# VectorE in place of GpSimd in the front of a convolution and LoRA-MLP kernel, five raw weight buffers, and kernel strips laid out in pairs of heads and fetched in one transfer each

## The chip, the cores and the metric

One Trainium2 chip, eight cores, one program. Each core takes 16 of the 128 batch rows and works alone: nothing is exchanged. The time is the device time of the slowest core, in microseconds (us), as a median of runs.

## What is computed

```
x = x + S4(x)      # per head h (32): y = causal convolution of x with K[h], length 512, + D[h]*x, masked by length
  dtA = A*dt;  K[h,l] = 2 Re sum_n Ct[h,n] exp(dtA[h,n] * l),  Ct = C (exp(dtA)-1)/A      # 64 states n
x = x + MLP(x)     # gate, up: 512 -> 1376, down: 1376 -> 512, each + 0.5 * B[idx](A[idx] x), rank 16
  act = silu(gate) * up;  out = down(act)
```

Here `idx` chooses one of 16 LoRA adapters for each batch row. A core has 16 x 32 = 512 tokens of width 512.

## The kernel before

All matmuls of size are in f16 with each operand split in a high and a low half (x = hi + lo), three passes each: hi·hi, lo·hi, hi·lo. ScalarE (ACT) writes the high half, VectorE (DVE) the low one. The program is written out by hand in one block for each engine, with semaphores between them. Each engine runs its list in the order in which it stands there, so a wait holds all that is behind it.

**The parameters.** VectorE computes exp, angles and coefficients for all 32 heads in small operations on the tile `chain` (128 x 32 or 64 elements). The last ones are `two_sums` (L531, L535), which give `coef_p` and `coef_q`.

**The convolution kernels K** are made in four groups of 8 heads. The 512 lags are split as 32 a + c: K is the matmul of a factor over 16 values of a and one over 32 values of c. For group i there are, in order: `angles(i)` (GpSimd, L1235), `phases(i)` (VectorE: `turn`, `fraction`, `size`, L481 to L490), `sines(i)` (ScalarE, L773 to L777), `exponents(i)` (GpSimd, L1231), `decays(i)` (ScalarE, L781), `factors(i)` (VectorE, L547 to L553), `second_factor(i)` (GpSimd, L1251), `kernel_sum(i)` (TensorE, eight small f32 matmuls, L903), then `kernel_high(i)` (ScalarE, L785) and `kernel_low(i)` (VectorE, L558). `kernel_store` (L353) writes both halves to `kd` in HBM; `strip_load` (L358) reads them back so that partition p holds the kernel shifted by p lags. Of such strips the convolution takes its stationary operands: `conv(g)`, 64 matmuls at L936.

**The data of the convolution.** `xr` is x, reversed within chunks of 64. It is loaded to 64 partitions in four pieces into the tile `stage`; ScalarE writes its high half (`xr_high`, L752) and a scaled copy (`xr_scaled`, L759), GpSimd the low half (`xr_low`, L1257; the last one on VectorE, L579), and VectorE copies both to the other 64 partitions (`xr_copy`, L573), so that one matmul takes the high and the low half of K at once.

**After conv(g)**: `conv_low` (ScalarE, L835), `conv_add` (VectorE, L631 to L639), `x1_high` (ScalarE, L840), `x1_low` (VectorE, L644). The last two give the f16 halves of group g that gate and up take.

**Weights** come in 18 pieces (`w_load`, L1134) into `NRAW` = 3 raw f32 buffers and are split by `w_high` (L769) and `w_low` (L600); a buffer is loaded again when its `w_low` is done. The LoRA matrices B are gathered into the tile `wd`, split into `stage` (`b_high` L822, 128 x 2752; `b_low` L605), and copied by 20 transfers of 32 rows into `bp` (`pair_b`, L1173), the last four copies by VectorE (`pair_b_low`, L613). As `stage` also holds `xr`, `b_high(0)` waits for the last `xr_low`. The rows of A are gathered, turned by TensorE (`turn_a`, L999) and split (`a_high` L828, `a_low` L619).

**TensorE's order** is: kernel_sum(0), 28 matmuls on zeros (L911), turn_a(0), kernel_sum(1 to 3), conv(0), turn_a(1), conv(1), gate and up of group 0 for two blocks (48 matmuls of 128 columns, L968), conv(2), the same of group 1, conv(3), then a run of 168 such matmuls that begins with group 2 (`early_gate_up`, L968), the LoRA down projection (L1024), 24 and 24 matmuls of block 3 with the first `lora_up` (L984), and then `gate_up(4)` and all that follows. The start of `gate_up(4)` (24 matmuls of 512 columns, L953) is a place that all cores pass; behind it they do the same work up to the end.

**SyncE's queue (SP)** issues, in this order: parameters, four pieces of xr, w_load(0), x_load(0), x_load(1), kernel_store(0), w_load(1), the strips of groups 0 to 2, x_load(2), the strips of group 3 (after conv(0), whose buffer they take, and kernel_store(3)), w_load(2), x_load(3), w_load(3), eight pair transfers, w_load(4), twelve pair transfers, the remaining w_loads, the output. Stores 1 to 3 of K are issued by ScalarE.

## Time and profile before

| | |
|---|---|
| median of 3 runs (lowest, highest) | 176.76 us (176.49, 176.79) |
| the profiled execution, its own time | 177.32 us |
| its span on the slowest core (core 3) | 175.0 us |
| spans of the eight cores | 168.4, 174.6, 172.6, 175.0, 171.0, 170.4, 170.2, 175.0 us |
| busy time: TensorE, VectorE, ScalarE, GpSimd | 137.8, 104.8, 67.5, 29.3 us |
| mean share of the 16 DMA engines on the SP queue | 49.0% |

A view of the chain of waits follows the work back from the last instruction; each of its rows has a start, a length and what ran or was waited for. "issue" there is time in which the engine waited for nothing that the profile shows. The profiled execution took 2.32 us more than the span of its slowest core, and 0.56 us more than the median of the runs.

### The profile page before, as it was taken

The numbers are of one execution on the slowest core, as the hardware profiler recorded it, in microseconds if no ns is written. First come the engines' busy times: TensorE is split into PE (matmuls) and PEld (weight loads), VectorE is DVE, ScalarE is ACT, GpSimd is POOL, SyncE is SP. The second block draws the span as 40 slices with busy tenths as digits, with TensorE's granted clock in tenths as the row PEclk, the third lists the DMA queues.
The fourth block names the chain that finished last, engine by engine and source line by source line (L and its number), as shares of the span: only waits on it lengthen the run. The fifth ranks groups of instructions, "written<-read, shape, count | busy, mean of one in ns | idle before, by whom it ended". The sixth has DMA issues, their size and how long they took to land.

```text
span 175.0 us, 3419 instructions; the slowest of 8 cores (168.4 to 175.0 us)
## 1 busy us (share of the span) xinstructions
PE 137.8 (79%) x1449; PEld 101.7 (58%) x1449; DVE 104.8 (60%) x195; ACT 67.5 (39%) x101; POOL 29.3 (17%) x33
## 2 busy tenths in 40 slices
PE   0000086399499899397999998999999999999994
PEld 0000086298499799396565456474656944554993
DVE  3798989894977859805847657755598300030400
ACT  3168463854358233024464556643674200010000
POOL 2697817240000000000284000000000000000000
PEclk9999999957999999789999999999999999999999
DMA  3999979829999999999589955751000000000230
GB/s 70 194 277 372 291 252 183 192 53 221 214 194 216 307 165 203 208 218 204 166 248 281 316 187 161 233 194 36 24 4 0 0 4 0 0 0 0 76 137 30
DMA packets 7502, 26.83 MB, mean 153 GB/s; under 512 B 1336, under 2 KB 1984, under 8 KB 6720
## 3 DMA queue, kind: packets, MB, share of 16 engines
q1 hardware_dynamic: 6160, 20.25, 49.0%
q0 software_dynamic: 1184, 6.32, 10.1%
q8 instruction: 11, 0.18, 0.5%
q10 hardware_dynamic: 144, 0.05, 0.2%
q14 instruction: 3, 0.02, 0.1%
HBM read 21.97 MB, written 1.13 MB: 132 GB/s over the span
## 4 chain that ended last, share of the span: by engine, by line
PE 52%; DMA 19%; DVE 16%; ACT 5%; issue 5%; SPq 1%; ACTq 0%; DVEq 0%
PE ps L1082 16%; PE ps L953 14%; PE ps L968 7%; DMA early<-kd 6%; DMA kd<-khl 5%; DMA wraw<-wall 5%; PE ps L1052 3%; PE ps L1071 3%; PE ps L936 2%; DMA ints_sb<-ints 2%; DVE chain L449 2%; PE ps L984 2%; DVE bp L548 2%; DVE bp L547 2%; PE ps L1090 2%
## 5 line engine op out<-in xcount | busy, mean ns | idle before, releaser
L953 PE MATMUL ps<-xs,wgu 128*128 128x512 f16 (+1 forms) x192 | 43.1, 379 | 0.0
L953 PEld LDWEIGHTS ps<-xs,wgu 128*128 128x128 f16 (+1 forms) x192 | 18.9, 101 | 19.8
L1082 PE MATMUL ps<-early,wd 128*128 128x512 f16 (+3 forms) x165 | 29.6, 336 | 0.0
L903 PE MATMUL ps<-bp 128*16 128x32 f32 x64 | 3.3, 218 | 26.5 <-DVE bp L553 26.5
L1082 PEld LDWEIGHTS ps<-early,wd 128*128 128x128 f16 (+1 forms) x165 | 15.9, 98 | 11.4
L968 PE MATMUL ps<-xs,wgu 128*128 128x128 f16 x288 | 18.3, 227 | 3.8 <-issue 3.8
L968 PEld LDWEIGHTS ps<-xs,wgu 128*128 128x128 f16 x288 | 17.5, 103 | 4.1 <-issue 4.1
L903 PEld LDWEIGHTS ps<-bp 128*16 128x16 f32 x64 | 2.8, 113 | 26.9 <-DVE bp L553 26.9
L936 PE MATMUL ps<-early 128*128 128x128 f16 (+1 forms) x192 | 13.1, 236 | 3.6 <-DMA early<-kd 3.6
L936 PEld LDWEIGHTS ps<-early 128*128 128x128 f16 x192 | 12.9, 159 | 4.0 <-issue 4.0
L769 ACT ACTIVATE wgu<-wraw 128x1024 f16<-128x1024 f32 (+1 forms) x11 | 11.3, 1026 | 9.1 <-PE ps L968 7.7
L600 DVE SCALAR_TENSOR_TENSOR wgu<-wraw,wgu 128x1024 f16<-128x1024 f32 (+1 forms) x11 | 13.2, 1200 | 2.5 <-ACT wgu L769 2.2
L675 DVE SCALAR_TENSOR_TENSOR tf<-ps,small_sb 128x512 f32<-128x512 f32 x2 | 1.4, 692 | 22.1 <-PE ps L1071 15.4
L717 DVE TENSOR_TENSOR early<-early 128x512 f16<-128x512 f32 (+1 forms) x11 | 7.6, 692 | 7.7 <-ACT early L878 7.0
L878 ACT ACTIVATE early<-early 128x512 f16<-128x512 f32 (+1 forms) x11 | 6.9, 630 | 13.4 <-DVE early L714 12.0
L714 DVE SCALAR_TENSOR_TENSOR early<-ps,early 128x512 f32<-128x512 f32 (+1 forms) x11 | 7.5, 686 | 7.4 <-ACT early L875 7.4
L733 DVE SCALAR_TENSOR_TENSOR xs<-ps,x 128x512 f32<-128x512 f32 (+1 forms) x5 | 2.9, 585 | 13.8 <-PE ps L1090 13.8
L875 ACT ACTIVATE early<-ps 128x512 f32<-128x512 f32 (+1 forms) x11 | 6.4, 585 | 10.9 <-PE ps L984 10.9
L1217 POOL DMA_INDIRECT stage<-ad_tab,idx x2 | 2.2, 1121 | 49.9 <-DVE bp L613 49.6
L984 PEld LDWEIGHTS ps<-tm,bp 96*128 96x128 f16 (+1 forms) x176 | 6.8, 100 | 2.3
L1257 POOL TENSOR_TENSOR early<-stage,early 64x1024 f16<-64x1024 f32 x3 | 6.9, 2286 | 1.5 <-ACT stage L759 1.5
L892 ACT ACTIVATE th<-tf 128x512 f16<-128x512 f32 x1 | 0.6, 629 | 16.8 <-DVE tf L675 16.8
(131 smaller groups left out, 217.2 us busy)
## 6 DMA issues: line engine op xcount, KB each, us to landing
wraw<-wall SPq DMA_DIRECT2D x15, 512.0 KB, 8.8
early<-kd SPq DMA_DIRECT2D x6, 576.0 KB, 8.7
bp<-stage SPq DMA_DIRECT2D x20, 172.0 KB, 10.7
ad_hl<-kd SPq DMA_DIRECT2D x2, 576.0 KB, 12.4
stage<-xr SPq DMA_DIRECT2D x4, 256.0 KB, 8.8
x<-xa SPq DMA_DIRECT2D x4, 256.0 KB, 13.7
y<-xs SPq DMA_DIRECT2D x3, 256.0 KB, 2.8
wraw<-wall SPq DMA_DIRECT2D x1, 384.0 KB
```

Source lines behind the costliest of these rows:

```text
L600: v.scalar_tensor_tensor(lo, raw_view(i), S_W, hi, ALU.mult, ALU.subtract).then_inc(s_wl, 1)
L714: v.scalar_tensor_tensor(af[rows, m % 2], ps[rows, BANKS[m % len(BANKS)][1], :], S_ACT / G_SCALE, sg[rows, m % 2], ALU.mult, ALU.mult).the ...
L717: v.tensor_tensor(act[rows, m, 1], af[rows, m % 2], act[rows, m, 0], ALU.subtract).then_inc(s_actl, 1)
L769: s.activation(hi, raw_view(i), ACT.Copy, scale=S_W).then_inc(s_wh, 1)
L875: s.activation(sg[rows, m % 2], ps[rows, BANKS[m % len(BANKS)][0], :], ACT.Silu, scale=1 / G_SCALE).then_inc(s_sg, 1)
L878: s.activation(act[rows, m, 0], af[rows, m % 2], ACT.Copy).then_inc(s_acth, 1)
L936: last = mm(y[:, k0:, hh % HQ], t, xr_hl[:, :, h, xc].rearrange("p e (k b) -> p k e b", b=NB), start=first, stop=final, skip_group_check=True)
L953: last = mm(o, wgu[:, m % NGU, we, c:c + f], xs_k[xe][:, :, k], start=(k == 0 and we == 0 and xe == 0), stop=False)
L968: last = mm(o, wgu[:, m, we, c:c + P], xs_k[xe][:, 2 * hg:2 * hg + 2, k], start=(hg == 0 and k == 0 and we == 0 and xe == 0), stop=False, ...
L984: last = mm(o, bp[0:96, j, g, m * P:m * P + f], tm[0:96, g, j].rearrange("p (h b) -> p h b", b=2), start=False, stop=(j == NPAIR - 1), ski ...
L1082: mm(ps[:, bank or DOWN_BANK[k], cols], wd[0:kf, we, w], act[0:kf, m, ae, cols], start=(m == 0 and we == 0 and ae == 0), stop=False)
L1257: g.tensor_tensor(xr_l[0:CHUNK, q * HG:(q + 1) * HG].rearrange("p h n -> p (h n)"), raw, xr_h[0:CHUNK, q * HG:(q + 1) * HG].rearrange("p h ...
```

## The change

Seven edits, on all engines:

1. **GpSimd keeps only its gathers** (A's now ahead of B's). `angles` and `exponents` (one operation of 128 x 1536 for all groups) and `second_factors` go to VectorE, `xr_low` too.
2. **xr is loaded to 128 partitions**, each row twice. The two copies take the place of `xr_scaled` and `xr_copy`, which are gone. `xr_high` and `xr_low` now cover 128 partitions.
3. **K is kept in pairs of heads**: in `kd` and in the strips two heads stand next to each other inside a lag, where there were eight. `kernel_store` writes rows of 128 bytes, formerly 512.
4. **One strip transfer for each group**, to 128 partitions (partition 2c + e for shift c and half e), in rows of 2304 bytes; formerly two transfers to 64 partitions with rows of 9216 bytes.
5. **Five raw weight buffers**: the fourth is the tile `chain`, the fifth a new tile that holds K's halves earlier on.
6. **ScalarE's order**: `xr_high(0)` comes after the decays, `a_high` ahead of `conv_low(0)`, `xr_high(2)` and `(3)` and `w_high(1)` between the convolutions' steps, and both `b_high` ahead of `conv_low(2)`.
7. **SP's order**: xr in pieces between the other loads; the strips of groups 0 and 1 ahead of w_load(1). On TensorE turn_a(1) moves ahead of kernel_sum(3).

```diff
-            for i in range(1, NHG):
-                kernel_sum(i)
+            kernel_sum(1)
+            kernel_sum(2)
+            turn_a(1)
+            kernel_sum(3)
             conv(0)
-            turn_a(1)
...
         def strip_load(eng, g):
+            src = bass.AP(kd.tensor, g * 2 * KZ * HG,
+                          [[HI, CHUNK], [KZ * HG, 2], [KZ * HI, HO], [1, STRIP * HI]])
+            eng.dma_start(strips[g], src).then_inc(s_strip[g], 16)
...
-NRAW, NGU = 3, 4
+NRAW, NGU = 5, 4
+        raw_bufs = [wraw[:, 0], wraw[:, 1], wraw[:, 2], chain[:, 0:WP], khl_raw[:, :]]
...
+                op(f"angles{i}", tt(theta[i], bc(t_im[:, i * HG:(i + 1) * HG], NE),
+                                    lags.unsqueeze(1).to_broadcast([P, HG, NE]), ALU.mult))
+            op("exponents", tt(mag_all, bc(d_re, NE), lags.unsqueeze(1).to_broadcast([P, NH, NE]), ALU.mult))
+                op(f"second_factors{i}", tt(fac2[i], mag[i][:, :, FAC2], sin_t[i][:, :, FAC2], ALU.mult))
...
             factors(0)
             phases(1)
             kernel_low(0)
+            factors(1)
             phases(2)
-            xr_copy(0)
-            factors(1)
+            kernel_low(1)
+            xr_low(0)
+            factors(2)
             phases(3)
-            kernel_low(1)
-            factors(2)
+            kernel_low(2)
             factors(3)
-            kernel_low(2)
-            xr_copy(1)
+            xr_low(1)
...
+            a_low(0)
+            kernel_low(3)
+            a_low(1)
             w_low(0)
-            kernel_low(3)
-            xr_low(3)
-            a_low(0)
             conv_add(0)
-            xr_copy(2)
-            a_low(1)
             x1_low(0)
             w_low(1)
+            xr_low(2)
             conv_add(1)
-            xr_copy(3)
             x1_low(1)
+            xr_low(3)
             b_low(0, 0)
             conv_add(2)
             b_low(0, 1)
```

How the lists change at three places follows. First VectorE, from the factors of group 0 to the first low half of K (L547, L562: factors; L481, L494: turn; L558, L574: kernel_low). Before:

```order
L547 TENSOR_TENSOR bp<-chain,bp 128x128 [waits vector_step,trig_ready]
L548 TENSOR_TENSOR bp<-chain,bp 128x128
L551 TENSOR_TENSOR bp<-bp 128x128 [waits vector_step,decays_ready]
L553 TENSOR_TENSOR bp<-bp 128x128 [waits vector_step]
L481 TENSOR_SCALAR bp<-bp 128x8x16 [waits angles_ready]
L482 TENSOR_SCALAR bp<-bp,small_sb 128x8x32
L486 SCALAR_TENSOR_TENSOR bp<-bp 128x384 [waits vector_step]
L490 SCALAR_TENSOR_TENSOR bp<-bp 128x8x16 [waits vector_step]
L558 SCALAR_TENSOR_TENSOR khl<-ps,khl 16x256 [waits kernel_high]
```

And of the change:

```order
L562 TENSOR_TENSOR bp<-chain,bp 128x128 [waits vector_step,trig_ready]
L563 TENSOR_TENSOR bp<-chain,bp 128x128
L566 TENSOR_TENSOR bp<-bp 128x128 [waits vector_step,decays_ready]
L567 TENSOR_TENSOR bp<-bp 128x256
L569 TENSOR_TENSOR bp<-bp 128x128 [waits vector_step]
L489 TENSOR_TENSOR bp<-chain,small_sb 128x384 [waits vector_step]
L494 TENSOR_SCALAR bp<-bp 128x8x16 [waits vector_step]
L495 TENSOR_SCALAR bp<-bp,small_sb 128x8x32
L499 SCALAR_TENSOR_TENSOR bp<-bp 128x384 [waits vector_step]
L503 SCALAR_TENSOR_TENSOR bp<-bp 128x8x16 [waits vector_step]
L574 SCALAR_TENSOR_TENSOR khl_raw<-ps,khl_raw 16x256 [waits kernel_high]
```

Two operations more stand in each group, the second factors (128x256) and the angles (128x384).

Second, ScalarE from the last store of K to conv_low of group 2 (L835, L831: conv_low; L840, L836: x1_high; L828: a_high; L822, L824: b_high; L758: xr_high; L769: w_high). Before:

```order
L353 DMA kd<-khl 16x2x256 [waits kernel_low]
L835 ACTIVATE tm<-ps 128x512 [waits conv_done]
L828 ACTIVATE a_hl<-ps 128x2x256 [waits a_turned]
L828 ACTIVATE a_hl<-ps 128x2x256
L840 ACTIVATE xs<-x 128x512 [waits x1_ready]
L835 ACTIVATE tm<-ps 128x512 [waits conv_parts_summed,conv_done,xr_low]
L822 ACTIVATE stage<-wd 128x2752 [waits b_in0,last_xr_low]
L840 ACTIVATE xs<-x 128x512 [waits x1_ready]
L822 ACTIVATE stage<-wd 128x2752 [waits b_in1]
L835 ACTIVATE tm<-ps 128x512 [waits conv_parts_summed,conv_done]
```

And of the change:

```order
L361 DMA kd<-khl_raw 16x8x64 [waits kernel_low]
L831 ACTIVATE tm<-ps 128x512 [waits conv_done]
L836 ACTIVATE xs<-x 128x512 [waits x1_ready]
L769 ACTIVATE wgu<-wraw 128x1024 [waits w_in1]
L758 ACTIVATE early<-stage 128x1024 [waits xr_in2]
L831 ACTIVATE tm<-ps 128x512 [waits conv_parts_summed,conv_done]
L836 ACTIVATE xs<-x 128x512 [waits x1_ready]
L758 ACTIVATE early<-stage 128x1024 [waits xr_in3]
L824 ACTIVATE stage<-wd 128x2752 [waits b_in0,xr_low]
L824 ACTIVATE stage<-wd 128x2752 [waits b_in1]
L831 ACTIVATE tm<-ps 128x512 [waits conv_parts_summed,conv_done]
```

The halves of A have left this stretch, two `xr_high` and a `w_high` have come into it, and the two `b_high` stand next to each other behind the last xr.

Third, SP's queue from the first store of K to the last strips (L361: kernel_store; L1144: x_load; L367: strip_load; L1130: w_load; L1134: xr_load), in the change:

```order
L361 DMA kd<-khl_raw 16x8x64 [waits kernel_low]
L1144 DMA x<-xa 128x512
L367 DMA early<-kd 128x4x1152 [waits kernel_stored0,kernel_zeros_stored]
L367 DMA early<-kd 128x4x1152 [waits kernel_stored1]
L1130 DMA wraw<-wall 128x1024
L1134 DMA stage<-xr 128x1024
L1144 DMA x<-xa 128x512
L367 DMA ad_hl<-kd 128x4x1152 [waits kernel_stored2]
L1134 DMA stage<-xr 128x1024
L1144 DMA x<-xa 128x512
L367 DMA early<-kd 128x4x1152 [waits conv_done,kernel_stored3]
```

Four strip transfers stand where there were eight, and the third and fourth piece of xr are behind strips.

## Rows read from the trace of the kernel before

**Rows 1.** Cores: span from first to last instruction, mean granted TensorE clock.
```profile
core 0: 168.4 us, clock 0.970
```

**Rows 2.** Chain of waits of core 0: start, length (us), what ran.
```profile
58.57 3.89 PE ps L936 x64
62.46 9.39 PE ps L968 x168
...
83.61 5.18 PE ps L953 x24
```

**Rows 3.** Chain of waits of core 3, from the last strips on.
```profile
49.00 11.08 DMA early<-kd
...
70.45 2.70 issue
73.15 4.64 PE ps L968 x57
```

**Rows 4.** Chain of waits of core 7, from the pair transfers on.
```profile
71.12 17.49 DMA bp<-stage
...
90.86 5.18 PE ps L953 x24
```

**Rows 5.** Groups of core 3 by form: count | busy us, mean ns | idle before.
```profile
L446 DVE TENSOR_SCALAR chain<-chain 128x32 f32<-128x32 f32 x1 | 0.8, 809 | 0.0
L449 DVE SCALAR_TENSOR_TENSOR chain<-chain 128x32 f32<-128x32 f32 x5 | 3.4, 684 | 0.0
L531 DVE TENSOR_TENSOR chain<-chain 128x128 f32<-128x128 f32 x2 | 1.1, 542 | 0.1
L535 DVE TENSOR_TENSOR chain<-chain 128x64 f32<-128x64 f32 x2 | 1.0, 478 | 0.1
L639 DVE TENSOR_TENSOR x<-x,tf 128x512 f32<-128x512 f32 x4 | 2.8, 692 | 0.1
L600 DVE SCALAR_TENSOR_TENSOR wgu<-wraw,wgu 128x1024 f16<-128x1024 f32 x10 | 12.2, 1224 | 2.5 <-ACT wgu L769 2.2 <-issue 0.3
L605 DVE SCALAR_TENSOR_TENSOR stage<-wd,stage 128x1376 f16<-128x1376 f32 x4 | 6.3, 1584 | 0.0
L769 ACT ACTIVATE wgu<-wraw 128x1024 f16<-128x1024 f32 x10 | 10.5, 1046 | 9.1 <-PE ps L968 7.7 <-DMA wraw<-wall 1.4
L840 ACT ACTIVATE xs<-x 128x512 f16<-128x512 f32 x4 | 2.5, 631 | 6.1 <-DVE x L639 6.1
L822 ACT ACTIVATE stage<-wd 128x2752 f16<-128x2752 f32 x2 | 5.0, 2490 | 0.0
```

**Rows 6.** Timeline of core 3: start, length, engine, line, tiles.
```profile
11.28 0.91 DVE L482 TENSOR_SCALAR bp<-bp,small_sb 128x256 f32<-128x256 f32 x1
...
18.71 0.75 DVE L547 TENSOR_TENSOR bp<-chain,bp 128x128 f32<-128x128 f32 x1
19.27 2.16 POOL L1257 TENSOR_TENSOR early<-stage,early 64x1024 f16<-64x1024 f32 x1
19.38 2.20 DVE L548 TENSOR_TENSOR bp<-chain,bp 128x128 f32<-128x128 f32 x1
...
22.01 0.29 DVE L553 TENSOR_TENSOR bp<-bp 128x128 f32<-128x128 f32 x1
...
33.85 0.28 DVE L548 TENSOR_TENSOR bp<-chain,bp 128x128 f32<-128x128 f32 x1
...
36.36 5.01 PE L936 MATMUL ps<-early 128*128 128x128 f16 x64 [0.27 <-DMA early<-kd]
```

**Rows 7.** Core 3, DMA issues: KB, median us from issue to landing; and a window.
```profile
early<-kd SPq DMA_DIRECT2D x6, 576.0 KB, 8.7
kd<-khl ACTq DMA_DIRECT2D x3, 16.0 KB, 4.1
kd<-khl SPq DMA_DIRECT2D x1, 16.0 KB, 2.0
...
45.00:50.00 5.00, 4.00 (x66) 4.03 (x67) 4.61 (x7) 0.63 (x1) 0.00 (x0) 1.00 0.97 206
```

More of the change, by code:

```diff
@@ L50 @@
 HQ = HG // 2
+HI = 2
+HO = HG // HI
 XCOL = KL * NB
@@ L250, in build @@
         s_strip = [sem(f"strips_in{i}") for i in range(NHG)]
-        s_xrh, s_xrs, s_xrc = [sem(n) for n in ("xr_high", "xr_scaled", "xr_copied")]
-        s_xrl, s_xrd = sem("xr_low"), sem("last_xr_low")
+        s_xrh, s_xrl = sem("xr_high"), sem("xr_low")
         s_y, s_ym, s_x1, s_xh, s_xl = [sem(n) for n in ("conv_done", "conv_masked", "x1_ready", "x1_high", "x1_low")]
@@ L495, in _ @@
             decay_step()
+            angles(0)
             after("s1")
@@ L556, in kernel_low @@
                 dve.wait_ge(s_kh, i + 1)
-                hi, lo = [khl[:, i, e].rearrange("a c h -> a (c h)") for e in range(2)]
+                hi, lo = [khl[:, i, e].rearrange("a h c -> a (h c)") for e in range(2)]
                 v.scalar_tensor_tensor(lo, ps[0:CA, K_BANK[i], 0:HG * CC], S_K, hi, ALU.mult,
@@ L561, in phases @@
             def phases(i):
+                angles(i)
                 turn(i)
@@ L779, in decays @@
             def decays(i):
-                act_e.wait_ge(s_mag, i + 1)
+                act_e.wait_ge(s_v, V["exponents"])
                 s.activation(mag[i], mag[i], ACT.Exp).then_inc(s_exp, 1)
@@ L784, in kernel_high, with a_high @@
                 act_e.wait_ge(s_k, i + 1)
-                s.activation(khl[:, i, 0].rearrange("a c h -> a (c h)"), ps[0:CA, K_BANK[i], 0:HG * CC], ACT.Copy,
+                s.activation(khl[:, i, 0].rearrange("a h c -> a (h c)"), ps[0:CA, K_BANK[i], 0:HG * CC], ACT.Copy,
                              scale=S_K).then_inc(s_kh, 1)
+            def a_high(i):
+                act_e.wait_ge(s_at, i + 1)
+                for half in range(2):
+                    s.activation(a_part(0, i, half), turned_a(i, half), ACT.Copy, scale=S_W).then_inc(s_ah, 1)
             act_e.wait_ge(s_zero, 1)
             s.activation(warm[:, 0:1], zrow[0:NH, 0:1], ACT.Sin)
-            xr_high(0)
-            xr_scaled(0)
-            xr_high(1)
             act_e.wait_ge(s_v, V["turn_step"])
@@ L799, in _ @@
             s.activation(warm[:, 1:2], zrow[0:NH, 0:1], ACT.Sin)
+            xr_high(0)
+            sines(1)
             kernel_high(0)
-            xr_scaled(1)
-            sines(1)
-            xr_high(2)
             sines(2)
             kernel_high(1)
-            sines(3)
+            xr_high(1)
             act_e.wait_ge(s_kl, 2)
             kernel_store(s, 1)
-            xr_high(3)
-            xr_scaled(2)
+            sines(3)
             kernel_high(2)
-            w_high(0)
+            a_high(0)
             act_e.wait_ge(s_kl, 3)
             kernel_store(s, 2)
+            a_high(1)
             kernel_high(3)
-            w_high(1)
+            w_high(0)
             act_e.wait_ge(s_kl, 4)
@@ L822, in b_high @@
                 s.activation(b_dense[:, i, 0], b_raw[i], ACT.Copy, scale=S_W).then_inc(s_bh, 1)
-            def a_high(i):
-                act_e.wait_ge(s_at, i + 1)
-                for half in range(2):
-                    s.activation(a_part(0, i, half), turned_a(i, half), ACT.Copy, scale=S_W).then_inc(s_ah, 1)
             def conv_low(g):
@@ L842, in _ @@
             conv_low(0)
-            for i in range(2):
-                a_high(i)
             x1_high(0)
-            act_e.wait_ge(s_xrl, NHG - 1)
+            w_high(1)
+            xr_high(2)
             conv_low(1)
-            act_e.wait_ge(s_xrd, 1)
+            x1_high(1)
+            xr_high(3)
+            act_e.wait_ge(s_xrl, NHG)
             b_high(0)
-            x1_high(1)
             b_high(1)
@@ L919, in conv @@
             def conv(g, heads=range(HG)):
[L920 removed]
+                pe.wait_ge(s_xrl, g + 1)
                 if g == 1:
@@ L1161, in _ @@
             sp.wait_ge(s_y, 1)
-            for e in range(2):
-                strip_load(sp, NHG - 1, e)
+            strip_load(sp, NHG - 1)
             w_load(2)
```

128 lines of the change are left out of this document (45 added, 83 removed).

## The prediction

> **What bounds the kernel now.** I read the spans of the cores first. Core 0 needs 168.4 us [rows 1] and the slowest two, 3 and 7, 175.0, for the same work. The chains of waits tell why. All cores pass one place, the start of gate_up(4), called G here. Core 0 passes it at 83.6 and core 7 at 90.9 [rows 2, 4]; from there to the end core 0 takes 168.4 − 83.6 = 84.8 us and core 7 takes 175.0 − 90.9 = 84.1. So the tail is TensorE's own work, the same everywhere, and the change can win or lose only ahead of G (about 84.4 us stand behind it).
>
> Three things set G. In core 0 TensorE goes from conv(3) at 58.57 without a gap into the run of 168 matmuls at 62.46, and is at G 21.15 us later [rows 2]. In core 3 the last strips, asked for at 49.0, take 11.08 us; later TensorE stands still for 2.70 us with nothing to wait for, and the 57 matmuls behind that take 4.64 us instead of the 3.19 that 57/168 of core 0's 9.39 would be [rows 2, 3]: after the gap its clock was low. In core 7 the pair transfers of B land 17.49 us after the last issue, and G comes 2.25 us behind their landing, at 90.86 [rows 4].
>
> **The change part by part.** All times are from a core's start.
>
> *VectorE up to factors(0).* Now they end at 22.30 [rows 6]. While GpSimd works on tensors (its L1257 at 19.27 to 21.43), VectorE's small operations are slow: L548 takes 2.20 us there and 0.28 later [rows 6]. Taken away with GpSimd's arithmetic: the five L449 take 3.4 where five of 0.19 would be 0.95, so 2.45; L446 0.81 − 0.19 = 0.62; the two L531 1.1 − 0.6 = 0.5; the two L535 1.0 − 0.5 = 0.5 [rows 5]; L482 0.91 − 0.35 = 0.56, L547 0.75 − 0.28 = 0.47, L548 1.92 [rows 6]. Sum 7.0. (The 0.19 and 0.35 are estimates from L548's undisturbed 0.28.) Added: angles(0), 384 wide, 0.5, and exponents, 1536 wide, 1.8 (both by L639's 0.69 for 512 and L600's 1.22 for 1024 [rows 5]), second factors 0.3. Sum 2.6. factors(0) then end at 22.3 − 7.0 + 2.6 = **17.9**.
>
> *Up to conv(0).* Before, VectorE had idle time here and GpSimd ran beside it; now VectorE is the thread. A group costs it angles 0.5, turn to size 1.4, factors with second factors 1.5 and kernel_low 0.4. From 17.9: phases(1) 19.8; kernel_low(0) waits for ScalarE's sines(1) and kernel_high(0), ready at 20.8, done 21.2; factors(1) 22.7, phases(2) 24.6. kernel_sum(1) stands behind 28 warm-up matmuls and turn_a(0) on TensorE (18.9 to 24.9), so kernel_low(1) runs at 26.0 to 26.4. xr_low(0) 1.2, 27.6; factors(2) 29.1; phases(3) 31.0; wait for sines(3) and kernel_high(2) 1.1, kernel_low(2) 32.5; factors(3) 34.0; kernel_sum(3) 1.2: conv(0) starts at **35.2**, now at 36.36 [rows 6]. So of 4.4 us won by 17.9, some 3 are spent again on the moved work and on xr_low.
>
> *From conv(0) to the run of 168.* conv(0) takes 5.01 now [rows 6]; I take 4.8, end at 40.0. Then ScalarE and VectorE hand to each other without slack, each piece priced by its row [rows 5]: conv_low 0.7 (as L840, 0.63, with its wake-up), conv_add 2.2 (three passes as L639), x1_high 0.7, w_high(1) 1.05, w_low(1) 1.2, xr_low(2) 1.2 (as L600; x1_low(0) lies inside), conv_add(1) 2.2, x1_high(1) 0.7, xr_high(3) 1.05 (as L769), xr_low(3) 1.2, both b_high 5.0 (L822, 2.49 each), conv_low(2) 0.6, conv_add(2) 2.2, b_low(0,1) 1.55 (L605), x1_low(2) 0.7. Sum 22.05: group 2 is ready at **62.1** and the run of 168 starts, against 62.46 in core 0 [rows 2]. TensorE needs only conv(1 to 3) and 96 matmuls between 40 and 62 (some 17 us with conv(0)'s successors at 3.9 and 2.7 each), so it idles about 4 us ahead of the run. G = 62.1 + 21.15 = **83.3**, on each core whose transfers are in time.
>
> *Transfers.* The cover of all this is that strips come in time. Strips now move at 206 GB/s with the DMA engines at 0.97 [rows 7], 1.18 MB in 5.7 us. Issued at about 24, 31 and 38 (a store of K lands 2.0 to 4.1 us after issue [rows 7], more behind strips), they land near 30, 37 and 46; the fourth xr piece near 48, needed by xr_high(3) at 49.9; the last strips near 54, needed by conv(3) at about 57 at the latest. For a strip transfer of the new form, both ends: nothing better than a weight load's rate (3.5 us), nothing worse than the same time for each row as now. A present row of 9216 bytes moves in at most three packets, 384 for a group; 512 rows at their time give 7.9 us. I take 5.7, the same bytes at the same rate. The stores' rows of 128 bytes I price at nothing: conv(0) has 5 us of slack over its strips; twice 2.0 us would still be covered.
>
> A page of the Trainium skill, SBUF — State Buffer, Door 1: The DMA port swizzle, says that a transfer to partitions 0 to 63 reaches half of the ports and gets about half the rate of one to all 128; the trace agrees with its slow side, 206 GB/s. By that rule a strip transfer would take 3.5 us, and the sum would stay as it is, for nothing on the path waits for strips then; it lowers the chance of the first rival.
>
> *Five raw buffers.* w_load(5) and (6) are issued behind the pair transfers in either case, so nothing moves ahead of G. Behind G, later loads are asked for two pieces earlier. The tails of rows 1, 2 and 4 show no more than 0.7 us of difference, so it is priced 0 (ends: +0.3 from transfers in each other's way, −0.7).
>
> *What the slowest core has on top.* 83.3 is no core's promise. The idle 4 us ahead of the run invite the low clock that core 3 shows after its gap (1.45 us [rows 2, 3]); and gaps as its 2.70 us depend on busy DMA engines, which will still be busy with B's pairs from 57 on. From 0.2 (none) to 5 (both gaps, both clocks); I take 1.2 + 2.7 = 3.9, core 3's size, because the worst of eight counts. G of the slowest core = 87.2, span 87.2 + 84.4 = 171.6. This is 3.4 less than 175.0; the profiled execution would take 171.6 + 2.3 = 173.9 for its 177.3, and the median, 0.56 lower, **173.4 us**.
>
> **The rivals.** *First, strips cost by their rows, and the kernel gets slower.* Speaking for it: four times as many rows, shifted by 4 bytes where they were by 16. Against it: the bytes are the same. With 7.9 us for each: strips 0 land at 32.4, strips 1 at 40.3, w(1), two pieces of x and xr (1.3 MB) at 44.7, strips 2 at 52.6, the last xr at 54.4 (4.5 late), the last strips at 63.2. conv(3) ends at 67.1, G = 67.1 + 21.15 + 3.9 = 92.2, the median 92.2 + 84.4 + 1.8 = 178.4. It begins to cost above 6 us for a transfer and turns the sign above 7.3.
>
> *Second, B's pairs.* Both b_high now wait for the last xr_low and end at 57.2; the pair transfers are issued from there, where core 7's last one is issued 71.1 [rows 4]. If issuing takes 15 us and the last one again lands 17.5 later, they land at 89.7, G = 92 and the median is 92 + 84.1 + 1.8 = 177.9. Against it: strips are no longer in the queue at that time, so the landing should come by 80 to 84. It decides if they land after 85.
>
> *Third, better than forecast.* conv's 64 matmuls have 80 columns in the mean and take 3.89/64 = 61 ns each, those of 128 columns at L968 take 9.39/168 = 56 [rows 2]: the narrower ones are the slower, so their stationary side, read at a step of 16 bytes, costs. At a step of 4 bytes conv(0) may take 3.7 instead of 4.8, and everything behind it, ending at G, moves up 1.1. With only 1.5 us of gap and clock, G = 83.7 and the median is 83.7 + 84.4 + 1.8 = 169.9.
>
> On this a rule speaks too: the same page, same section, says that SBUF has lines of 16 bytes, that reads which stay in a line go at full rate and that each step to a new line costs. By it the old step of 8 heads pays at every element and the new one is free; the sum would be 172.3 instead of 173.4. I don't take it, as no row shows such a load at a small step.
>
> *Fourth, it does not do what it says.* GpSimd's arithmetic might not be what slows VectorE; then the 7.0 stay and the 2.6 come on top: 173.4 + 7.0 = 180.4. The row of L1257 beside L548 [rows 6] speaks against it.
>
> **How the numbers follow.** The forecast (171 to 175.5) has 0.55, strips 0.12, pairs 0.12, better 0.18, the fourth 0.03. The range 169.0 to 178.0 takes in the five us between no gap and both gaps, and leaves out a quarter of the third (0.05), the upper part of the first two (0.11) and the fourth (0.03). Faster or slower means by over 0.2%, 0.35 us, about what a measurement of this kernel can tell from no change. Faster: 0.53 + 0.18 + 0.06 of the first two = 0.77; same 0.04; slower 0.19.
>
> **What would show it.** Right: VectorE's operations at their undisturbed length, factors(0) done near 17.9, conv(0) near 35, TensorE idle ahead of the run of 168 for x1_low(2) and not for a strip, G between 83 and 87 on all cores and closer together than now. Wrong: conv waiting for "DMA early<-kd", lora_up waiting for "DMA bp<-stage", or a tail that differs from 84.4.

## The result and the profile after

The changed kernel is slower by a little: the ratio to the kernel before is 1.0062, 95% interval 1.0033 to 1.0092 (medians of 26 runs each 179.05 and 177.26 us). Some runs of every kernel fall into a slower state, with a lower clock on one die; the ratios leave them out and the medians do not, so 1.0062 is not the quotient of the two. I had forecast 173.4 us. The profiled execution took 177.66 us; its slowest core, core 0, has a span of 175.8.

The spans and granted clocks of the cores:

```profile
core 0: 175.8 us, clock 0.942
core 1: 171.7 us, clock 0.950
core 2: 170.7 us, clock 0.950
...
core 4: 175.7 us, clock 0.942
```

The front did what was forecast, and a little more. Here is VectorE's timeline on core 0 (start, length, engine, line, operation), then TensorE's:

```profile
16.91 0.29 DVE L569 TENSOR_TENSOR bp<-bp 128x128 f32<-128x128 f32 x1
20.11 0.41 DVE L574 SCALAR_TENSOR_TENSOR khl_raw<-ps,khl_raw 16x256 f16<-16x256 f32 x1 [1.00 <-ACT khl_raw L785]
```

```profile
33.07 2.61 PE L931 MATMUL ps<-early 128*128 128x128 f16 x64
41.51 4.15 PE L931 MATMUL ps<-early 128*128 128x128 f16 x64 [5.83 <-DMA early<-kd]
```

factors(0) is the first row: done at 17.20, where I had 17.9 and the kernel before 22.30 [rows 6]. conv(0) starts at 33.07 (35.2 forecast, 36.36 before) and takes 2.61 us instead of 5.01 [rows 6], so both its start and its length did better than the sum had them. The two lengths do not compare the weight loads alone: the granted clock was 1.00 in the 2.61 and 0.50 in the 5.01. At 1.00 the kernel before takes 4.05 for 64 such matmuls (conv(3) of core 0, which the timeline has with this length and the chain with 3.89 [rows 2]). The second row above is conv(1), behind a wait: at a granted clock of 0.56 it takes 4.15.

From there on, this is the chain of waits of core 0, to be held against those of before [rows 2, 3]:

```profile
25.22 7.33 DMA kd<-khl_raw
...
36.60 19.57 DMA stage<-xr
56.19 1.07 ACT early L758
57.28 1.24 DVE early L586
58.56 2.38 issue
60.94 2.48 ACT stage L824
...
66.25 1.50 DVE stage L612
67.75 0.61 DVE xs L651
68.50 11.16 PE ps L963 x168
...
91.42 5.18 PE ps L948 x24
```

One reads it from the bottom. G, the start of gate_up(4), is at 91.42; the run of 168 ahead of it starts at 68.50 and takes 11.16 us (9.39 in core 0 before [rows 2]). What released it, back through x1_low(2), conv_low(2) and both b_high (L824, the first of them lies in the 2.38 "issue"), is the split of the fourth xr piece at 56.19, and this piece was asked for at 36.60 and landed 19.57 us later. I had it land at 48. All eight chains have this wait on stage<-xr, with 13.1 to 19.6 us; in the mean of the cores the split of this piece starts at 53.1. The second store of K took 7.33 us where stores took 4.1 before [rows 7]. The strips behind that store are issued only when it has landed. From G to the end core 0 needs 175.8 − 91.42 = 84.4 us, as forecast.

The DMA issues of core 0 (KB each, median us from issue to landing):

```profile
early<-kd SPq DMA_DIRECT2D x3, 1152.0 KB, 8.8
...
stage<-xr SPq DMA_DIRECT2D x4, 512.0 KB, 12.5
...
ad_hl<-kd SPq DMA_DIRECT2D x1, 1152.0 KB, 19.1
```

and its stretches (busy time of each engine, granted clock, DMA share, GB/s):

```profile
40.00:45.00 5.00, 3.49 (x52) 3.52 (x53) 1.16 (x2) 1.13 (x2) 0.00 (x0) 0.50 0.95 190
45.00:50.00 5.00, 3.35 (x63) 3.17 (x61) 3.26 (x5) 1.54 (x2) 0.00 (x0) 0.99 0.88 157
50.00:55.00 5.00, 0.00 (x0) 0.01 (x1) 1.48 (x3) 0.63 (x1) 0.00 (x0) 0.70 0.98 340
55.00:60.00 5.00, 4.98 (x81) 5.00 (x82) 1.23 (x1) 2.52 (x2) 0.00 (x0) 0.62 1.00 321
```

The queues are busy throughout, and TensorE does nothing from 50 to 55: it waits for strips 2 (ad_hl<-kd), 19.1 us on the way. Its granted clock is 0.70 in this stretch and 0.62 in the next, in which conv(2) runs.

### The profile page after: what moved, and what is told of

The parts are those of the page before. It is cut to its first block, busy times and chain, and to the rows that moved or that the text cites. A ratio compares the mean times of both kernels' runs of the same rounds, so it can differ in the third digit from the quotient of the medians.

```text
span 175.8 us, 3393 instructions; the slowest of 8 cores (169.8 to 175.8 us)
## 1 busy us (share of the span) xinstructions
PE 134.5 (76%) x1449; PEld 98.4 (56%) x1449; DVE 98.3 (56%) x203; ACT 64.3 (37%) x98; POOL 11.2 (6%) x18
## 3 DMA queue, kind: packets, MB, share of 16 engines
q0 software_dynamic: 1184, 6.32, 10.2%
## 4 chain that ended last, share of the span: by engine, by line
PE 57%; DMA 17%; DVE 14%; ACT 4%; issue 3%; SPq 3%; DVEq 0%
PE ps L948 22%; PE ps L1078 16%; DMA stage<-xr 11%; PE ps L963 6%; DMA kd<-khl_raw 4%; PE ps L979 3%; PE ps L1048 3%; PE ps L1067 3%; DMA ints_sb<-ints 2%; PE ps L1020 2%; PE ps L1086 2%; ACT stage L824 1%; DVE bp L499 1%; DVE bp L527 1%; DVE tm L694 1%
## 5 line engine op out<-in xcount | busy, mean ns | idle before, releaser
L931 PE MATMUL ps<-early 128*128 128x128 f16 (+1 forms) x192 | 9.3, 214 | 5.8 <-DMA early<-kd 5.8
L931 PEld LDWEIGHTS ps<-early 128*128 128x128 f16 x192 | 9.1, 107 | 5.9 <-issue 5.9
L681 DVE SCALAR_TENSOR_TENSOR tf<-ps,small_sb 128x512 f32<-128x512 f32 x2 | 1.4, 691 | 19.6 <-PE ps L1067 15.4
L874 ACT ACTIVATE early<-early 128x512 f16<-128x512 f32 (+1 forms) x11 | 6.9, 630 | 13.4 <-DVE early L720 12.7
L607 DVE SCALAR_TENSOR_TENSOR wgu<-wraw,wgu 128x1024 f16<-128x1024 f32 (+1 forms) x7 | 8.3, 1184 | 4.5 <-ACT wgu L769 4.2
L931 PE MATMUL ps<-early,ad_hl 128*128 128x128 f16 (+3 forms) x64 | 4.2, 248 | 6.7 <-DMA ad_hl<-kd 6.7
L586 DVE SCALAR_TENSOR_TENSOR early<-stage,early 128x1024 f16<-128x1024 f32 x4 | 4.9, 1218 | 6.8 <-ACT early L758 6.8
L769 ACT ACTIVATE wgu<-wraw 128x1024 f16<-128x1024 f32 (+1 forms) x7 | 7.1, 1012 | 3.4 <-DMA wraw<-wall 3.4
L931 PEld LDWEIGHTS ps<-early,ad_hl 128*128 128x128 f16 x64 | 4.1, 127 | 6.8 <-issue 6.8
## 6 DMA issues: line engine op xcount, KB each, us to landing
stage<-xr SPq DMA_DIRECT2D x4, 512.0 KB, 12.5
ad_hl<-kd SPq DMA_DIRECT2D x1, 1152.0 KB, 19.1
```

Source lines behind the costliest of these rows:

```text
L607: v.scalar_tensor_tensor(lo, raw_view(i), S_W, hi, ALU.mult, ALU.subtract).then_inc(s_wl, 1)
L769: s.activation(hi, raw_view(i), ACT.Copy, scale=S_W).then_inc(s_wh, 1)
L874: s.activation(act[rows, m, 0], af[rows, m % 2], ACT.Copy).then_inc(s_acth, 1)
L931: last = mm(y[:, k0:, hh % HQ], t, xr_hl[:, :, h, xc].rearrange("p e (k b) -> p k e b", b=NB), start=first, stop=final, skip_group_check=True)
```

## The experiments

The theories: **rows** (four times as many rows make strips and stores late), **order** (the third and fourth xr piece stand behind 2.3 MB of strips), **volume** (xr is 1.05 MB heavier). Five sets of kernels ran, each set on one chip beside the kernel before. The changed kernel ran in the first measurement and again in the fourth set, so most differences from it are differences between sets. I read for each run, from TensorE's timelines, when the run of 168 starts and how long it takes, as means over the eight cores of the profiled execution. The changed kernel was profiled twice and gave 65.4 and 64.0 for the start, so a single difference under 1.5 us says nothing.

**1. Eight and four heads inside the lag.**

```
-HI = 2
+HI = 8        (second run: HI = 4)
```

> Edit: the interleave goes back from two heads to eight (HI = 8), everything else as in the changed kernel: one strip transfer to 128 partitions, but of rows of 9216 B instead of four of 2304 B, and store rows of 512 B instead of 128 B. Theory T1 (the transfers cost by their rows: in the changed kernel strips 1 land 8.8 us after issue, strips 2 19.1, the store of the K of group 1 takes 7.3): strips 1 land within 6.5 us of their issue, the store of group 1 within 5, the last xr piece by about 50 instead of 56.2, the run of 168 starts by about 64 instead of 68.5, gate_up(4) of the slowest core at 86 to 88 instead of 91.4; a matmul of conv(0) is back at about 61 ns at full clock (5 us for 64 in place of 2.6). Ratio to the kernel before 0.975 to 0.99. Theory T2 (the megabyte of xr more and the order of the queue, whatever the rows): landings within 1 us of the changed kernel's, gate_up(4) at 90 to 92, ratio 1.005 to 1.02, since conv(1) to conv(3) lose their narrow steps.

> Edit: four heads inside the lag instead of two (HI = 4): strip rows of 4608 B, store rows of 256 B. T1 (rows): lies between the changed kernel and the one with eight: strips 1 land 6.5 to 8 us after issue, last xr piece at 51 to 54, ratio 0.98 to 1.0; if there is a point between 2304 and 4608 B from which rows cost nothing more, as with eight. T2 (queue order and volume): landings as in the changed kernel, ratio 1.003 to 1.01. conv(0) tells what the step of the weight load costs: 2.6 us with two heads, 5 with eight before; here about 2.6 if only neighbours within 8 B matter, 3.5 or more if it goes in proportion.

Eight: ratio 1.0113 (1.0070 to 1.0157). Four: no interval came out; its two lower times are 177.3 and 179.8, where the kernel before had 176.2 at best in that set. The run of 168 starts at 63.7 and 64.9. Core 0 taken alone would speak for the rows: with eight heads its strips 2 take 10.0 us instead of 19.1, and the last xr split starts at 49.4 instead of 56.2. The means of the cores do not: strips 2 take 12.5 us, against 15.3 and 12.6 in the two profiles of the changed kernel, and the last xr split starts at 51.1, against 53.1 and 51.7.

A sum over the queue says it best. From the issue of strips 1 to the landing of the last xr piece 4096 KB move (two strips, w(1), xr(2), x(1), xr(3)). The changed kernel needs 20.5 us for them in the mean of the cores, 205 GB/s, and the kernel with eight heads 21.1 us, 199 GB/s; the kernel before moved 206 GB/s [rows 7]. Three pairs differ in nothing but four heads against two: both orders of experiments 2 and 6, and the fillers of experiment 7. In each the run of 168 starts earlier with four, by 0.4, 0.5 and 0.7 us. That agrees with a cost of the rows near half a microsecond, which no single difference here could show, and as the reason for the miss the theory falls. The time of the run with eight heads says less, because that kernel also gives up conv's faster matmuls.

**2. xr ahead of all strips.**

```
             xr_load(1)
             w_load(0)
+            xr_load(2)
+            xr_load(3)
...
-            xr_load(2)
...
-            xr_load(3)
```

> Edit: the third and fourth xr piece are issued on SyncE right behind the first W piece, ahead of all strip transfers, instead of between strips 1, 2 and 3. T2 (the last xr piece stands behind 1.2 MB of strips, and b_high hangs on it): xr is in by about 35, the wait of 13 to 20 us on stage<-xr is gone from the chain, b_high at about 50 to 53 instead of 58.5, the run of 168 begins when strips 2 allow it, gate_up(4) at 87 to 89, ratio 0.98 to 0.99. T1 (rows of the strips): xr is in early, but strips 2 land as late as before or later (55 or more, since the same bytes are in front of them), the run of 168 starts within 1.5 us of the changed kernel's 68.5, ratio 1.00 to 1.01.

Ratio 0.9933 (0.9876 to 0.9990). The chain of core 0:

```profile
27.90 8.69 DMA early<-kd
...
36.73 4.44 PE ps L931 x64
...
50.80 1.05 ACT early L758
51.87 1.24 DVE early L586
...
53.15 2.38 issue
55.53 2.48 ACT stage L824
...
63.09 11.13 PE ps L963 x168
```

No DMA stands behind 37 us in it: the split of the last xr piece (50.80) now waits for its turn on ScalarE. G of the slowest core is 88.99 (91.56 before this edit). Two things eat into the gain. conv(0) starts at 36.8 in the mean instead of 33.6, since xr now delays the stores and strips 0; and the chains of cores 1, 3, 4, 5 and 7 now go through w(1), 13.3 to 15.4 us on its way behind the strips. To see whether the gain came from the chip, the kernel was run again beside the changed kernel:

> The changed kernel itself, as the yardstick on this chip for the three others: ratio 1.003 to 1.009 by its first measurement if the chip is like the first. Strips 1 land 8 to 9 us after issue, gate_up(4) between 85 and 92 over the cores.

> The third and fourth xr piece ahead of all strips once more, beside the changed kernel on one chip. Order theory: 1.0 to 1.5% below the changed kernel's own ratio here, and below 1. If the first 0.993 came of its chip: within 0.5% of the changed kernel.

On that chip the changed kernel stood at 1.0374 (1.0306 to 1.0443), this one at 0.9985 (0.9936 to 1.0035). There the order is worth 3.8%, between runs of one set; the 1.3% between 1.0062 and 0.9933 is a difference of two sets. Both times the kernel with xr early is at or below the kernel before, and the changed one is above it. How much the order gives I can't say closer: the 3.8% rest on three runs of the changed kernel, the medians of all its runs and of this one's (183.16 and 178.93) are 2.3% apart, and the profiles show less, a run of 168 that starts at 63.7 and 63.5 instead of 65.4 and 64.0. Against my expectation for the changed kernel, its own ratio differed by 3% between the sets.

**3. Three raw buffers.**

```
-NRAW, NGU = 5, 4
+NRAW, NGU = 3, 4
```

> Edit: the ring of raw W buffers back from five to three (NRAW = 3), the rest as in the changed kernel. If the two further buffers are worth nothing (my prediction): ratio within 0.3% of the changed kernel's 1.006. If their early loads crowd the pairs and the strips: fewer W bytes before 75, bp<-stage no longer 10 to 13 us on cores 3, 5, 6, 7, ratio 0.99 to 1.0. If they carry the stretch after gate_up(4): waits of the split steps on W transfers come up, ratio 1.012 or more.

Ratio 1.0186 (1.0125 to 1.0247), above the 1.0062, but of another set, and the ratio of one and the same kernel has moved by more than that between sets. On cores 1, 5 and 7 the chain goes through a weight load behind G; core 5:

```profile
89.99 0.33 SPq L1130
90.32 4.64 issue
94.96 8.88 DMA wraw<-wall
...
103.86 1.07 ACT wgu L769
...
112.35 5.18 PE ps L948 x24
```

The load could be issued only when VectorE had split the piece whose buffer it takes, at 89.98. Core 3 of the kernel before, one of its two slowest, has the same wait of 8.77 us at 92.59 in its chain, and the chains of the changed kernel have none there on any core. Yet the wait costs little: from G to the end the cores need 84.8 us in the mean with three buffers, and 84.8 with five; at worst 86.2 and 86.3. So what the traces show behind G agrees with the price of nothing that I had put on the buffers, and the 1.2% between the two ratios is not shown to be theirs.

**4. Strips as two transfers of 64 partitions, and xr on 64 partitions.**

```
+            for e in range(2):
+                src = bass.AP(kd.tensor, (g * 2 + e) * KZ * HG,
+                              [[HI, CHUNK], [KZ * HI, HO], [1, STRIP * HI]])
+                eng.dma_start(strips[g][e * CHUNK:(e + 1) * CHUNK], src)...
```

> Edit: each strip transfer to 128 partitions is split into two of 64 partitions and 256 rows of 2304 B, xr still doubled. If one transfer to 128 partitions moves no faster than two of 64 (the kernel before took 7.4 to 11 us for 576 KB x2, the changed one 8.8 for 1152 KB): strips 1 land within 1 us of the changed kernel's, start of gate_up(4) within 1 us in the mean, ratio 1.003 to 1.012. If the form of one transfer is worth what I predicted for it (5.7 us against 8): strips land 2 us later, ratio 1.015 or more. SyncE issues 0.6 us more for each group.

> Edit: xr is loaded to 64 partitions once (1.05 MB in all instead of 2.10) and VectorE copies each group's high and low parts to the other 64 (4 copies of 64x2048 float16, 1.05 us each in the kernel before); strips come as two transfers of 64 partitions, rows still of 2304 B. V (volume: from 35 us on the core's transfer queues are busy without a gap until past 85, so each byte more ahead of the run of 168 delays it; 1.05 MB at the 200 to 280 GB/s of these stretches is 3.7 to 5 us): last xr piece lands 3 to 5 us earlier than in the changed kernel (51 to 53), mean start of gate_up(4) over the cores down by 2 to 4 us from 88.3, ratio to the kernel before 0.98 to 0.995. Q (only the queue's order counts, volume does not): landings as in the changed kernel, and the copies cost VectorE 4 us, ratio 1.005 to 1.02. R (rows of 2304 B are the cause): as Q, since the rows stay.

> Edit: both: xr on 64 partitions with VectorE's copies, and its third and fourth piece issued ahead of all strips; strips as two transfers. V and Q both: xr early took the changed kernel from 1.006 to 0.993; if volume adds its own 3 us on top, ratio 0.975 to 0.985 and gate_up(4) of the slowest core at 84 to 87; if only the order counted, ratio 0.99 to 1.0, the copies' 4 us of VectorE included.

> Edit: strips as two transfers of 64 partitions and rows of 9216 B, as in the kernel before (HI = 8), with the rest of the change in place (front on VectorE, five buffers, xr doubled). Against the run with halved strips and rows of 2304 B (1.2 to 4% above the kernel before; 196 GB/s a busy engine at 30 to 40 us against 229 for whole strips): if the halving is what is slow, it stands as high, ratio 1.012 to 1.04, 195 to 210 GB/s a busy engine at 30 to 60; if only short rows to 64 partitions are slow, the 230 GB/s of the kernel before and a ratio of 1.0 to 1.012, as with one whole transfer of 9216 B.

The halved strips alone gave 179.9 us at best and 184.7 in the median, against 174.7 and 178.35 for the kernel before (no interval); with xr on 64 partitions as well, 1.0287 (0.9969 to 1.0604), that with xr early 1.0183 (0.9923 to 1.0443), both unclear. The starts of the run of 168 are 69.2, 69.7 and 64.1, against 65.4 and 64.0 for whole strips and 63.7 and 63.5 for whole ones with xr early. With eight heads halved strips give 66.6 against 63.7 whole. So in the order of the changed kernel halved strips start the run some 3 to 5 us later, with short rows and with long ones; with xr early, where xr is also on 64 partitions, only about 0.5 us. The times do not settle it. The one halved kernel that ran in a set with the changed kernel, the one with eight heads, has 1.0253 (1.0183 to 1.0323), less than the changed kernel's 1.0374. That the single transfer pays is likely by the profiles, and not shown in time. The chain of core 4 with halved strips still ends on xr:

```profile
26.05 8.57 DMA kd<-khl_raw
...
39.23 18.41 DMA stage<-xr
57.67 1.07 ACT early L759
...
69.98 5.03 PE ps L964 x60
```

**5. The megabyte.** xr on 64 partitions did not pay: the run of 168 starts at 69.7 against 69.2, though 1.05 MB less moved. The trial with whole strips (xr on 64 partitions, all of it early, eight heads) had to name the dimensions of the source in another order, as the copies of xr lie on partitions 64 to 127:

```
-                          [[HI, CHUNK], [KZ * HG, 2], [KZ * HI, HO], [1, STRIP * HI]])
+                          [[KZ * HG, 2], [HI, CHUNK], [KZ * HI, HO], [1, STRIP * HI]])
```

> Edit: xr to 64 partitions (1.05 MB less) with VectorE's four copies, all of it ahead of the strips, and strips in one transfer each to 128 partitions, with eight heads inside the lag. It tells the price of doubling xr where the strips are not halved. Port theory (a transfer to 64 partitions moves its bytes at about half the pace of one to 128: the runs with halved strips moved 196 and 160 GB/s a busy engine at 30 to 40 us against 229 and 278 with whole ones): xr doubled costs the queues nothing, so this run stands at the 0.993 of xr early or up to 0.5% above it (the copies' 4 us of VectorE, the slower conv weights). Volume theory: 1.05 MB less is 3 to 5 us, ratio 0.97 to 0.985.

It took 250.1 us. Chain and stretches of core 0:

```profile
51.89 48.21 DMA ad_hl<-kd
```

```profile
60.00:70.00 10.00, 0.00 (x0) 0.00 (x0) 0.95 (x2) 0.63 (x1) 0.00 (x0) 0.50 0.13 53
```

With the source's outermost dimension at 2 instead of 64, strips 2 are 48.2 us on their way, the first part of it behind strips 1, with the queues at 0.13, which is 2 of 16 engines. The Trainium skill says so in DMA: Bandwidth & Descriptors, Rules for kernel authors: a transfer whose outermost dimension is smaller than 16 uses at most as many engines. The trace agrees. So this run says nothing of the megabyte, and another was made. It loads only the first half of the columns of each xr piece, and the splits read that half twice, so that every instruction keeps its length. It leaves out the convolution of the other half's inputs, and its result is not the layer's; it only prices the bytes.

```
-                sp.dma_start(xr_raw[:, q * n:(q + 1) * n], xr[:, q * n:(q + 1) * n])
+                sp.dma_start(xr_raw[:, q * n:q * n + n // 2], xr[:, q * n:q * n + n // 2])
```

> Edit: of each xr piece only the first half of its columns is loaded (1.05 MB less, still 128 partitions), and the split reads this half twice, so that every instruction keeps its length; the convolution of the second half of each group's heads is left out by this (it uses the first half's inputs). It prices the doubling of xr by volume alone. Volume theory: last xr piece lands 3 to 5 us earlier, the run of 168 starts 2 to 4 us earlier, ratio 1.5 to 2.5% below the changed kernel's here. Order theory (it is the strips ahead of the last piece that make it late, 0.5 MB of xr counts for 1 to 2 us at most): 0.3 to 0.8% below.

Ratio 1.0166 (1.0103 to 1.0229) against the changed kernel's 1.0374 in the same set: 2.0% less, as the volume theory had it. But in its profile the run of 168 starts at 65.4 and the last xr piece's split at 53.1 in the mean, no earlier than in the changed kernel (65.4 and 64.0; 53.1 and 51.7). The profiled run was an unusually long one, 188.25 us. The time speaks for the volume, the one trace does not show it. That stays open.

**6. The third and fourth xr piece behind strips 0.**

```
             strips_in(0)
+            w_load(1)       (second run: behind strips_in(1), its splits behind those of xr)
+            xr_load(2)
+            xr_load(3)
             strips_in(1)
```

> Edit: on SyncE the second W piece and the third and fourth xr piece are issued right behind strips 0, ahead of the wait for the second store of K, where the changed kernel's queues stand idle (share 0.73 in the mean of the cores at 30 to 40 us, 157 GB/s or less). Order theory (what the changed kernel lost is that xr(2), xr(3) and w(1) stand behind strips 1 and 2): strips 0 land as early as in the changed kernel (conv(0) at 33 instead of 36.7 in the run with xr ahead of all strips), w(1) lands before 40 instead of 43 to 45, xr is out of the chain, the wait of 13 to 15 us on wraw<-wall too; gate_up(4) 84 to 87 over the cores, ratio 0.978 to 0.99. Saturation theory (the bytes up to 60 us set everything, wherever they stand): the second store of K and strips 1 land later by what is put ahead of them, ratio 0.99 to 1.0 as with xr ahead of all strips.

> Edit: xr(2) and xr(3) right behind strips 0, w(1) left behind strips 1, and on ScalarE and VectorE its split moved behind the two xr pieces. Order theory: as the sister run with w(1) early, but group 1 of conv is no longer held by w(1); if w(1) (landing at 43 to 45) still holds x1_high(1) and conv_low(2), gate_up(4) is 1 to 2 us later than there, ratio 0.983 to 0.995. Saturation theory: 0.99 to 1.0.

> Edit: the order with w(1), xr(2) and xr(3) behind strips 0, and four heads inside the lag (rows of 4608 B). If the row size does not matter: within 0.4% of its sister with two heads. If rows of 2304 B cost something under a full queue (229 GB/s a busy engine at 30 to 40 us in the changed kernel, 252 with four heads, 278 with eight): up to 1% faster than the sister, strips 1 landing 1 to 1.5 us earlier.

The third run is the first with four heads. On this chip cores 0 to 3 had a granted clock of 0.92 in the kernel before, where cores 4 to 7 had 0.96, and 0.89 to 0.91 in these three, and no ratio came out. So I compare cores 4 to 7 over all executions: their median span is 174.4, 173.3 and 172.8 us, against 173.3 for the kernel before. Nothing of the hoped 0.978 to 0.99 shows. In the first run the second store of K takes 9.6 to 10.1 us on four cores and 4.4 to 8.5 on three others whose chain shows it (5.6 to 8.5 in the changed kernel), and conv(1) starts at 46.1 instead of 41.3 in the mean. The run of 168 starts at 66.2, with four heads at 65.6. So bytes moved to the idle stretch push strips 1 back, as the saturation theory had it. The second run is an exception: with w(1) left behind strips 1 the run of 168 starts at 63.0, but G is at 88.6 in the mean, no earlier than in the changed kernel.

**7. Fillers against the low clock.**

```
             conv(3)
+            for _ in range(28):
+                mm(ps[:, BANKS[0][0], 0:P], zrow[:], zrow[:], start=False, ...)
```

> Edit: xr's last two pieces ahead of all strips, and 28 matmuls of zeros that add nothing to a bank under accumulation, between conv(3) and the run of 168, where TensorE stands idle for 1.6 to 3.6 us. Clock theory (part of what narrow conv steps gained is given back: conv(3) takes 2.6 us, TensorE then idles, and the run of 168 starts at the lower clock, 11.2 to 12.4 us on most cores instead of 9.4 to 9.5): the run takes 9.4 to 10 us on most cores, gate_up(4) 1 to 1.5 us earlier, ratio 0.5 to 0.8% below that of the run without the fillers (0.993 and 0.9985 on two chips). Rival: the clock was lost earlier, in the waits ahead of conv(2) and conv(3), and the fillers come too late: the run stays at 11 us or more and the ratio where it was, or they delay the run by up to 1 us.

> Edit: the same with four heads inside the lag. Without fillers its core medians were the lowest of all (171.5 us against 172.1 with two heads and 173.0 of the kernel before), conv's groups take a little longer, so less idle time stands before the run. Clock theory: run of 168 at 9.4 to 10 us, ratio at or below its sister's. Rival as there.

> Edit: xr's third and fourth piece ahead of all strips, as in the run that gave 0.993, and four heads inside the lag (rows of 4608 B) instead of two. R (rows): strips land 1 to 2 us earlier than there, ratio 0.98 to 0.988. V or Q (rows cost nothing): within 0.5% of 0.993, a little above it if conv's weight loads slow (conv(0) 2.6 us with two heads).

The run of 168 takes 9.8 us of TensorE's time in the mean of the cores before (9.6 without core 3, which stops in the midst of it), 10.8 and 10.7 in the changed kernel, 11.0 and 11.3 with xr early, 10.9 with xr early and four heads. At full clock it takes 9.5. In the changed kernel TensorE stood still for 3.4 to 4.2 us ahead of it on cores 0, 1, 3 and 4, and there it took 11.2 to 12.4 us; on the others, after 0.4 to 3.0 us, 9.5 to 9.9. With the fillers it takes 10.1 and 10.2. Core 4 of the last kernel:

```profile
55.43 2.77 PE L931 MATMUL ps<-early 128*128 128x128 f16 x64 [0.57 <-DMA early<-kd]
58.05 1.72 PE L1014 MATMUL ps<-zrow 128*128 128x128 f16 x28
61.17 9.54 PE L963 MATMUL ps<-xs,wgu 128*128 128x128 f16 x168 [1.40 <-DVE xs L651]
```

Five of eight cores run it at full clock there, and three with fillers and two heads; without fillers it is two of eight with four heads, and with two heads two in one profile and one in the other. The ratios are 0.9919 (0.9872 to 0.9965) with two heads and **0.9883 (0.9839 to 0.9928)** with four. The second is a version that beats both kernels, by 1.2% against the kernel before. By the profiles the fillers give the run back 0.7 to 1.2 us, and G is at 85.9 and 85.4 in the mean, against 86.5, 87.8 and 86.6 without them. What they alone give in time is not shown: their sister without them ran in other sets, with 0.9933 and 0.9985, and the intervals overlap. Four heads without fillers gave 174.7 to 176.5 us in three of its four runs, where the kernel before gave 174.7 at best in that set.

## Why the prediction was wrong, step by step

- *VectorE up to factors(0)*: right, 17.2 for 17.9; with GpSimd's arithmetic gone the operations have their undisturbed length. The fourth rival falls.
- *Up to conv(0)*: 33.07 for 35.2 on core 0, 33.6 in the mean. I had nearly two us too many on the moved work.
- *conv at its old stride's pace*: wrong to the safe side. conv(0) takes 2.61 us in core 0, not 4.8, and 2.9 in the mean. I had read the 5.01 [rows 6] as its pace, and it was run at a granted clock of 0.50. At 1.00, 64 matmuls take 2.59 us now (conv(3) of core 0) and 4.05 before; at 0.50, 4.42 (conv(1) of core 3) and 5.01. The mean weight load of core 0's conv fell from about 160 to 107 ns. This was my third rival's mechanism, and at full clock larger than I priced it (1.1 us); behind waits, at the lower clock, most of it is gone. The rule of the Trainium skill, SBUF — State Buffer, Door 1: The DMA port swizzle, that reads within a 16-byte line go at full rate, is what this agrees with; I had not taken it.
- *Transfers: the step that failed.* I took each strip transfer at 5.7 us and the fourth xr piece at 48. Strips took 8.8 us in the median of core 0, its strips 2 19.1, and the piece landed at 56.2, in the mean of the cores at 53.0. Its split then started 3.2 us after the 49.9 at which I needed it, and the run of 168 started at 65.4 in the mean, 3.3 us after my 62.1: the delay up to there is this wait. Two terms are in it. Strips 1 were issued at 32.6 in the mean, not 31, since the store ahead of them took 5.6 to 8.5 us and not the 2.0 to 4.1 of rows 7. And the 4096 KB from strips 1 to the last xr piece took 20.5 us, 205 GB/s; my 31 and 48 leave them 17 us, which is 247 GB/s (an estimate from these numbers). At the 206 GB/s of rows 7, which I used for the strips alone, they need 20.4 us, and the landing comes out at 53.0. So no transfer was slower than my row; I had let the pieces between the strips go at a higher rate than the row has (in my first rival 1.3 MB take 4.4 us, which is 295 GB/s). Moving only the xr pieces ahead takes that wait out of the chain (experiment 2).
- *The 3.5 us for a strip transfer to 128 partitions*, my estimate by the rule of the Trainium skill, SBUF — State Buffer, Door 1: The DMA port swizzle. Here the median strip transfer took 8.6 to 9.5 us on the eight cores, the queues being full. That two transfers to 64 partitions are slower than one to 128 is what the starts of the run of 168 point to, by 3 to 5 us in the order of the changed kernel.
- *From group 2 ready to G, +21.15*: 22.9 in core 0. The run of 168 took 11.16 at a partly low clock. I had this cost inside the 3.9 of the slowest core; in the mean core the run takes 1.0 us more than before.
- *G of the slowest core*: 91.6 instead of 87.2. The span came out at 175.8 instead of 171.6, which is 4.2 of the 5.65 us of the miss; the rest is that this profiled execution lies 1.4 us under its median, where I had put the median 0.56 under the profiled one.
- *Tail*: right on core 0, 84.4; counted from G in TensorE's timeline, 0.2 us earlier than in the chain, it is 84.3 to 86.3 over the cores. That it is the same on every core was not true of the kernel before either: core 1 needed 88.0 by the same count. *Five buffers at 0*: the tail with three is as long, 84.8 in the mean, so this price is not shown wrong.
- *First rival* (178.4 us; last xr at 54.4, G at 92.2): its numbers came out near (179.05, 56.2, 91.4), and that is in part luck. The late last xr piece is right. Its cause, the time of short rows, is not: with rows four times as long the same 4096 KB take 21.1 us. Nor is its path, conv(3) held by the last strips up to 63.2: conv(3) of core 0 starts at 61.7 without a wait, and b_high holds the run. (Its 7.9 us for a strip transfer is 7.6 by its own terms, 5.7 × 512/384.)
- *Second rival*: on cores 3, 5, 6 and 7 the chain goes on through bp<-stage, 10.2 to 13.4 us, after issues at 71.6 to 76.7. They land at 83 to 88, at the point from which I said they decide; as the xr wait lies ahead of them they carry it on and are not its cause. On cores 5 and 7 they add to it: G comes 22.3 and 23.1 us after the start of the run of 168, at full clock, instead of 21.15.

What stays open: the size of the megabyte's share, and why the changed kernel's ratio is 1.006 in one set and 1.037 in another. There its granted clock is 0.920 in the mean of cores and runs against 0.953 for the kernel before. The two profiles show where the time goes. G is as early in the second (88.4 against 88.3 in the mean), but from G to the end the cores need 86.9 to 88.6 us instead of 84.3 to 86.3: the granted clock is 0.81 on all eight cores from 100 to 105 us, where the first profile has 1.00. So the extra loss of that set lies behind G, and is not one of transfers. The kernels of experiment 7 have it too; what brought it on is not shown.

## What to carry to other kernels

When transfer queues are busy, a transfer has no duration of its own: write down everything that is issued ahead of it and not yet landed, divide by the one rate that the rows show, and ask what small piece a long chain hangs on. Read a duration of TensorE together with its granted clock before you take it as a pace. Idle time of TensorE can be paid twice, by the wait and by a low clock in what comes after it.

## What the runs showed of the hardware

- 64 matmuls with a weight load read at a step of 4 bytes took 2.59 us at a granted clock of 1.00 and 4.42 at 0.50; at a step of 16 bytes 4.05 and 5.01. The weight loads took 107 and about 160 ns in the mean.
- 4096 KB in strips and loads moved at 205 GB/s in the mean of the cores with rows of 2304 bytes, and at 199 with rows of 9216.
- Strips with an outermost source dimension of 2 moved at 53 GB/s with 0.13 of the engines; strips 2 landed 48.2 us after their issue.
- A store of 16 KB took 5.6 to 8.5 us beside bulk loads, 4.1 before [rows 7].
- With 28 matmuls of zeros in the idle time ahead of it, a run of 168 went at full clock on five of eight cores (four heads) and on three (two heads), against two and one or two without.
